# One more C product and the skip term on POOL, new operand addresses, a fourth dbx buffer

### What is the reference?

```python
def _mamba_dir(x, ip, cw, cb, xp, dw, db, alog, dpar, op):   # DI = 512, DS = 16, DCONV = 4
    xz = x @ ip
    xin, z = split(xz)
    xc = silu(causal_conv(xin, cw) + cb)
    dt, Bm, Cm = split(xc @ xp)
    delta = softplus(dt @ dw + db)
    A = -exp(alog)
    # per token t:  h = exp(delta_t * A) * h + (delta_t * xc_t) * B_t ;  y_t = sum_s h_s * C_t,s
    y = selective_scan(xc, delta, Bm, Cm, A) + xc * dpar          # the skip term
    return y * silu(z) @ op
# block: LayerNorm(forward + backward); layer: x = (block 0 + block 1) / 2 + x
```

### What was edited?

- POOL also multiplies state 11 with C; `c_wide` is loaded twice a round.
- ScalarE computes xc times the skip weight into `tmp` (slots 14 and 15), and POOL adds it to state 1's product. The diagonal weights and `begin_y` are gone, and state 0 starts `y_bank`.
- `xc`, `tmp`, `b_wide`, `fwd_in` start 2 floats after their allocation's start, `c_wide` 3, and `hs` gets a pitch of 388 floats.
- dbx has four buffers. For space, `res_in` shares `fwd_in` and is loaded later in the round, and `w_step` holds one direction with a load of its own.
- TensorE adds state 0 in slot 2, ahead of the low projection, and state 1 in slot 3; ScalarE's work beside the decays is spread over two places of a state; VectorE gates y after the third scan of state 1 and not the second.

```diff
 STAGES = 4
 
 SLOTS = 4
+APART = 2
+HS_PITCH = 388
 PARTS = (64, 0, 32)
 DT0 = 96
 NLOW = DT0 + DTR
 
...
+PE_LOW = 2
 PE_STEP = {3: (0, 1), 4: (2, 3)}
 PE_OUT = {5: 0, 6: 1}
 PE_VAR = 9
 PE_C_FIRST = range(2, 10)
+PE_X_FIRST = (1,)
...
-
-POOL_C = 1
+ACT_SKIP = {14: (0, 1), 15: (2, 3)}
+
+POOL_C = (1, 11)
 POOL_SUB, POOL_T1 = (6, 14), (8, 10)
 POOL_DELTA, POOL_DU = 11, 12
 POOL_NORM, POOL_FINAL = 13, 15
-POOL_TAPS, POOL_SKIP, POOL_ROWS = 3, 7, 11
+POOL_TAPS, POOL_ROWS = 3, 11
 
 DVE_GATE, DVE_OUT, DVE_ROWS = 1, {6: 0, 7: 1}, 9
 
 SP_OUT, SP_FWD, SP_B = 6, 8, 8
+SP_STEP, SP_RES = 9, 14
...
+        def sb_apart(name, *dims):
+            size = 1
+            for d in dims:
+                size *= d
+            flat = sb(name, [P, APART + size])[:, APART:]
+            return flat.rearrange("p (a n) -> p a n", a=dims[0]) if len(dims) == 2 else \
+                flat.rearrange("p (a b n) -> p a b n", a=dims[0], b=dims[1])
+
...
+        dbx = sb("dbx", [P, 4, MC, 1 + HALF])
+        hs = sb("hs", [P, 2, MC, HS_PITCH])[:, :, :, 0:1 + HALF]
...
+        fwd_in = sb_apart("fwd_in", KC, HALF)
+        sq = res_in = fwd_in
...
         def vector_products(s):
-            return s - 1 if s > POOL_C else s
+            return s - pool_products(s)
 
         def dbx_buffer(ch, s):
-            return dbx[:, (s + ch.half) % 3]
+            return dbx[:, s % 4]
...
+            def load_c(ch, k):
+                wait_apart(sp, pool_cmul_done, ch.g, pool_products(k), passed)
+                sp.dma_start(c_wide[:, :], b_dram[ch.half, DS + k].partition_broadcast(P)
...
+            def bring_res(ch):
+                if ch.back and ch.blk == 1:
+                    wait_apart(sp, norm_step, ch.dir, 1, passed)
                     wait_apart(sp, res_stored, ch.layer_start + CHUNKS, 0, passed)
                     sp.dma_start(res_in[:, :, :], half_of(res_dram, ch.b, ch.nh)).then_inc(res_loaded.sem, 16)
...
-                    if s == 0:
-                        load_c(cur)
+                    for n, k in enumerate(POOL_C):
+                        if s == (k - 3 if n else 0):
+                            load_c(cur, k)
                     if s + SLOTS < DS:
                         load_b(cur, s + SLOTS)
                     if prv is not None and s == SP_FWD:
                         keep_fwd(prv)
                     if s == SP_B:
                         store_b(nxt)
+                    if nn.first and s == SP_STEP:
+                        wait_apart(sp, step_made, nxt.g, MC, passed)
+                        load_w_step(nn.l, nn.st) if nn.st else load_w_step(NL - 1, 0)
+                    if prv is not None and s == SP_RES:
+                        bring_res(prv)
                     if s + SLOTS >= DS:
                         load_b(nxt, s + SLOTS - DS)
...
-            def set_skip(ch):
-                pool.wait_ge(weights_loaded.sem, weights_loaded.at(ch.stage, 16 * NW))
-                pool.wait_ge(y_added.sem, y_added.at(ch.g - 1, SKIPPED))
-                diagonal(skip_diag[:, :, :], skip[:, ch.back], MC).then_inc(skip_set.sem, 1)
+            def add_skip(ch):
+                k = POOL_C[0]
+                pool.wait_ge(skip_made.sem, skip_made.at(ch.g, MC))
+                pool.wait_ge(pool_cmul_done.sem, pool_cmul_done.at(ch.g, 1))
+                nc.gpsimd.tensor_tensor(hc[:, k % 2], hc[:, k % 2], tmp[:, :, :], ALU.add).then_inc(skip_added.sem, 1)
...
+            def times_c(ch, k):
+                pool.wait_ge(c_loaded.sem, c_loaded.at(ch.g, 16 * pool_products(k + 1)))
+                pool.wait_ge(scan_done.sem, scan_done.at(ch.g, MC * (k + 1)))
+                pool.wait_ge(y_added.sem, y_added.at(ch.g, k - 1))
+                nc.gpsimd.tensor_tensor(hc[:, k % 2], hs[:, k % 2, :, 1:], wide(c_wide[:, :]), ALU.mult
                                         ).then_inc(pool_cmul_done.sem, 1)
...
                 pool.wait_ge(du_ready.sem, du_ready.at(g, 1))
                 for s in range(DS):
                     pool.wait_ge(b_loaded[s % SLOTS].sem, b_loaded[s % SLOTS].at(g, 16 * (s // SLOTS + 1)))
-                    states = s - 2 + (cur.half == 0 and s < 2)
-                    pool.wait_ge(scan_done.sem, scan_done.at(g, MC * states))
+                    pool.wait_ge(scan_done.sem, scan_done.at(g, MC * (s - 3)))
                     nc.gpsimd.tensor_tensor(dbx_buffer(cur, s)[:, :, 1:], du[:, cur.half], wide(b_wide[:, s % SLOTS, :]), ALU.mult
                                             ).then_inc(dbx_ready.sem, 1)
-                    if s == POOL_C + 2:
-                        times_c(cur)
+                    if s - 2 in POOL_C:
+                        times_c(cur, s - 2)
+                    if s - 2 == POOL_C[0]:
+                        add_skip(cur)
...
-                if s == POOL_C:
+                if s in POOL_C:
...
             def add_state(ch, s):
-                if s == POOL_C:
-                    pe.wait_ge(pool_cmul_done.sem, pool_cmul_done.at(ch.g, 1))
+                if s == POOL_C[0]:
+                    pe.wait_ge(skip_added.sem, skip_added.at(ch.g, 1))
+                elif s in POOL_C:
+                    pe.wait_ge(pool_cmul_done.sem, pool_cmul_done.at(ch.g, pool_products(s + 1)))
                 else:
                     pe.wait_ge(cmul_done.sem, cmul_done.at(ch.g, vector_products(s + 1)))
+                if s == 0:
+                    pe.wait_ge(yg_ready.sem, yg_ready.at(ch.g, 0))
                 flat = hc[:, s % 2].rearrange("p m n -> p (m n)")
                 for c in range(0, MC * HALF, 512):
                     last = nc.tensor.matmul(y_bank[:, c:c + 512], ident[:, :], flat[:, c:c + 512],
-                                            start=False, stop=(s == DS - 1), skip_group_check=True)
-                last.then_inc(y_added.sem, 1)
-
-            def begin_y(ch):
-                pe.wait_ge(skip_set.sem, skip_set.at(ch.stage, 1))
-                pe.wait_ge(xc_ready.sem, xc_ready.at(ch.g, 1))
-                pe.wait_ge(yg_ready.sem, yg_ready.at(ch.g, 0))
-                for m in range(MC):
-                    cuts = [m * HALF] + [c for c in range(0, MC * HALF, 512) if m * HALF < c < (m + 1) * HALF] + [(m + 1) * HALF]
-                    for c0, c1 in zip(cuts, cuts[1:]):
-                        last = nc.tensor.matmul(y_bank[:, c0:c1], skip_diag[:, m, :],
-                                                xc[:, ch.half, m, c0 - m * HALF:c1 - m * HALF],
-                                                start=(c0 % 512 == 0), stop=False, skip_group_check=True)
+                                            start=(s == 0), stop=(s == DS - 1))
                 last.then_inc(y_added.sem, 1)
...
             def beside(s, cur, nxt, nn, prv):
                 if prv is not None and s in PE_OUT:
                     close(s, prv)
+                if s in PE_X_FIRST:
+                    convolve(s, nn, nxt, prv)
                 if nxt is not None:
                     prepare(s, nxt, prv)
-                convolve(s, nn, nxt, prv)
+                if s not in PE_X_FIRST:
+                    convolve(s, nn, nxt, prv)
...
                 for s in range(DS):
                     if s in PE_C_FIRST:
                         widen_c(cur, s)
+                    if s in (POOL_C[0] + 1, POOL_C[0] + 2):
+                        add_state(cur, s - 2)
                     beside(s, cur, nxt, nn, prv)
-                    if s == PE_SKIP:
-                        begin_y(cur)
                     if s not in PE_C_FIRST:
                         widen_c(cur, s)
-                    if s > 0:
+                    if s == 0 and prv is not None:
+                        add_state(prv, DS - 1)
+                    if s > POOL_C[0] + 1:
                         add_state(cur, s - 1)
-                    elif prv is not None:
-                        add_state(prv, DS - 1)
...
                 if s in ACT_CONV:
                     m = ACT_CONV[s]
                     if m == 0:
-                        act.wait_ge(y_added.sem, y_added.at(g - 2, SKIPPED))
+                        act.wait_ge(skip_made.sem, skip_made.at(g - 2, MC))
...
+            def read_step(ch, m):
+                g, half, back = ch.g, ch.half, ch.back
+                if m == 0:
+                    act.wait_ge(skip_added.sem, skip_added.at(g - 1, 1))
+                    act.wait_ge(delta_ready.sem, delta_ready.at(g, 0))
+                    act.wait_ge(weights_loaded.sem, weights_loaded.at(ch.stage, 16 * NW))
+                    act.wait_ge(a_ready.sem, a_ready.at(g - 1, 0))
+                act.wait_ge(step_made.sem, step_made.at(g, m + 1))
+                nc.scalar.activation(delta[:, half, m, :], STEP[m], ACT.Abs, bias=step_bias[:, back, m:m + 1])
+                nc.scalar.activation(tmp[:, m, :], STEP[m], ACT.Relu, bias=step_bias[:, back, m:m + 1]
+                                     ).then_inc(step_read.sem, 1)
...
+                for m in ACT_STEP.get(s, ())[:1]:
```

(110 more changed lines are left out.)

### What does the profiler show before the change?

The page is one execution under the profiler, slowest core; times in us unless marked ns, Lnnn a source line. Parts: engine busy times, 40 slices in busy tenths (PEclk is TensorE's granted clock), DMA queues, the critical chain, the costliest instruction groups (busy, mean ns, idle before and its releaser), DMA issues. The chain is left out here.

```text
span 12256.1 us, 147114 instructions
## 1 busy us (share of the span) xinstructions
PE 11274.9 (92%) x31734; PEld 5645.2 (46%) x31734; DVE 11099.0 (91%) x11556; ACT 8460.2 (69%) x16133; POOL 9688.1 (79%) x3157
## 2 busy tenths in 40 slices
PE   7999999999999999989999999999999999976899
PEld 3444444444444444444444444444444444444577
DVE  6999999999999999999999999999999999955333
ACT  6777777777777777777777777777777777731232
POOL 5888989998988999988888899998888999930000
PEclk9999999999999999999999999999999999987999
DMA  2111111111111111111111111111111111110000
GB/s 60 47 46 47 47 55 52 48 52 54 46 48 45 54 53 51 49 51 50 46 46 47 53 52 52 49 56 48 46 47 47 55 53 52 48 33 0 4 8 10
DMA packets 427594, 553.53 MB, mean 45 GB/s; under 512 B 87456, under 2 KB 407888, under 8 KB 426720
## 3 DMA queue, kind: packets, MB, share of 16 engines
q1 hardware_dynamic: 426720, 544.23, 15.0%
HBM read 493.68 MB, written 50.38 MB: 44 GB/s over the span
## 5 line engine op out<-in xcount | busy, mean ns | idle before, releaser
L570 POOL TENSOR_TENSOR dbx<-du,b_wide 128x1536 f32<-128x1536 f32 x2048 | 7038.4, 3449 | 727.7 <-DVE hs L1048 720.3
L1048 DVE TENSOR_TENSOR_SCAN hs<-a_bank,dbx 128x384 f32<-128x384 f32 (+1 forms) x7936 | 6967.5, 936 | 249.1 <-ACT a_bank L930 218.1
L930 ACT ACTIVATE a_bank<-delta,decay 128x384 f32<-128x384 f32 x7936 | 4497.8, 582 | 2262.7 <-DVE hs L1048 2223.9
L612 PE MATMUL y_bank<-hc,ident 128*128 128x512 f32 x12288 | 5650.3, 596 | 0.0
L612 PEld LDWEIGHTS y_bank<-hc,ident 128*128 128x128 f32 x12288 | 2286.2, 190 | 2517.0 <-issue 2278.0
L994 DVE TENSOR_TENSOR hc<-hs,c_bank 128x1536 f32<-128x1536 f32 x1920 | 3315.5, 1727 | 1.1 <-PE c_bank L602 0.8
L632 PE MATMUL prep_bank<-X,w_in 128*128 128x384 f32 x4144 | 1499.7, 495 | 209.9 <-DVE hs L1048 190.0
L668 PE MATMUL prep_bank<-xin,tap_diag 128*128 128x384 f32 x3120 | 1114.0, 493 | 60.5 <-ACT prep_bank L817 53.4
L632 PEld LDWEIGHTS prep_bank<-X,w_in 128*128 128x128 f32 x4144 | 749.1, 190 | 808.9 <-DVE hs L1048 274.6
L602 PE MATMUL c_bank<-bc_parts,pick 112*128 112x384 bf16 x1920 | 634.3, 330 | 396.2 <-DVE hc L994 392.5
L526 POOL TENSOR_TENSOR tmp<-tmp,du 128x1536 f32<-128x1536 f32 x258 | 889.6, 3448 | 8.6 <-ACT du L855 6.9
(11 more groups left out here) (166 smaller groups left out, 9731.7 us busy)
## 6 DMA issues: line engine op xcount, KB each, us to landing
b_wide<-bc_scratch SPq DMA_DIRECT2D x2052, 192.0 KB, 3.0
c_wide<-bc_scratch SPq DMA_DIRECT2D x128, 192.0 KB, 3.6
fwd_scratch<-fo SPq DMA_DIRECT2D x64, 384.0 KB, 2.5
fwd_in<-fwd_scratch SPq DMA_DIRECT2D x64, 384.0 KB, 3.4
res_scratch<-fo SPq DMA_DIRECT2D x32, 384.0 KB, 2.9
res_in<-res_scratch SPq DMA_DIRECT2D x32, 384.0 KB, 3.9
w_in<-in_L_conv_in_proj SPq DMA_DIRECT2D x9, 1024.0 KB, 5.6
bc_scratch<-low SPq DMA_DIRECT2D x129, 48.0 KB, 2.6
```

The source lines that it names most:

```text
L570: nc.gpsimd.tensor_tensor(dbx_buffer(cur, s)[:, :, 1:], du[:, cur.half], wide(b_wide[:, s % SLOTS, :]), ALU.mult).then_inc(dbx_ready.sem, 1)
L612: last = nc.tensor.matmul(y_bank[:, c:c + 512], ident[:, :], flat[:, c:c + 512], start=False, stop=(s == DS - 1), skip_group_check=True)
L930: return nc.scalar.activation(decay_bank(n)[:, 1:1 + HALF], delta[:, ch.half, c, :], ACT.Exp, scale=decay[:, ch.back, c, s:s + 1])
L1048: nc.vector.tensor_tensor_scan(hs[:, s % 2, c, first:], decay_bank(n)[:, first:1 + HALF], dbx_buffer(cur, s)[:, c, first:], 0.0, ALU.mult, ...
```

### How fast was the old version?

| | us |
|---|---|
| median of three runs | 12258.98 |
| profiled execution | 12257.91 |
| span of the profile | 12256.1 |
| TensorE busy (PE) | 11274.9 (92%) |
| VectorE busy (DVE) | 11099.0 (91%) |
| POOL busy | 9688.1 (79%) |
| ScalarE busy (ACT) | 8460.2 (69%) |
| POOL, dbx = du * B, 2048 operations | 7038.4 |
| VectorE, scans, 7936 records | 6967.5 |
| VectorE, C products, 1920 operations | 3315.5 |

### What was predicted before the run?

VectorE was taken to bound the rounds; 1.73 us saved less about 0.2 of new waits gave 1.53 us a round, 196 us in all. Predicted 12,060 us, range 11,975 to 12,150.

### What happened to the run time?

The edit saved 1.4% of the run time.

The changed kernel takes 12090.38 us (median of 4 runs, 12087.82 to 12095.24) beside 12258.24 us for the kernel before in the same comparison: a ratio of 0.9864, interval 0.9847 to 0.9881. That is 168 us less, in the range that was forecast (11,975 to 12,150) and 30 us above the forecast of 12,060.

A forecast was written before the change was run, and what follows sets the result against it.

The forecast's parts named there:

- VectorE sets the time of the rounds: In the 128 rounds: VectorE, busy 346.37 of 352 us, bounds them, so state 11's product leaving it saves time.
- The product was priced at its record's 1.73 us: State 11's product with C on VectorE: one operation of 1727 ns a round, 221 us at face value.
- POOL can take the work only if the new addresses speed it up: POOL's rounds: load rises from 77.6 to 84 us, over VectorE's 82.1, unless the new addresses make operations quicker.
- The estimate for that case: POOL stays at 3448 ns, reaches state 11's product about 5 us late, rounds grow some 3 us: about 12,650 us.
- POOL's new rate: POOL's operations with 8-byte offset: about 3170 ns, twenty gaining 0.28 us each, so about 78.5 us a round.
- New waits: VectorE, behind POOL coming up to 1 us late to state 11's product: about 0.2 us a round.
- Waits on dbx: VectorE's waits for POOL's dbx, 18.0 us in 47.75 rounds, nearly vanish with a fourth buffer.
- TensorE's slack: TensorE in the rounds: losing the skip matmuls opens slack but is not on the path; no saving was priced.

### Why the prediction held, and which of its terms were off

- **VectorE sets the time of the rounds, and a product less there is the gain.** Right, and the main cause of the outcome: with state 11's product alone given back to VectorE the changed kernel takes 12219.5 us in place of 12090.4, so 129 of the 168 us hang on it. The other parts together are worth 39 us: VectorE is then busy 37.5 us less than before with the same operations (11061.5 and 11099.0) and about as idle in the rounds; which part does it was not separated. The forecast laid its whole saving of 196 us on the product. That the measured 168 lies so near is partly luck: the product brought 67 us less than that, and 39 came from parts that were priced at nothing.
- **The product was priced at its record's 1.73 us, 221 us in 128 rounds.** Too high. Records of VectorE that follow each other at once overlap: a product behind a scan adds 1.64 us, and a scan 0.96 us behind a pause but 0.85 behind a scan. The 128 products are worth 213 us, and each new pause (idle time of VectorE before a scan) costs 0.1 us beyond its length. Against the kernel with the product given back, VectorE's busy time is 177 us less and not 213, mostly because there are 313 pauses more, and it is idle 49 us more: that leaves the 129, as closely as one trace of each tells it.
- **POOL can take the work only if the new addresses speed it up; otherwise the kernel becomes slower.** Right. With POOL's inputs in line again and all else as changed, dbx takes 3446 ns and the kernel 12903.9 us, 5% slower than before. The estimate for that case was 12,650 us, from a POOL that is late for state 11's product. It is late there (415 us of waits in all), but also with dbx for state 4 (182 us), behind the skip addition, and that term was missing: a round grew by 5 us and not by 3.
- **POOL's new rate was put at about 3170 ns, from the old C product, read as inputs 4 bytes apart.** This term was mis-sized: it is 2901 ns for dbx. The old product was no sample of one distance. Its `hs` rows were 385 floats long, so the first input lay 4, 8, 12 and 0 bytes past the second modulo 16 in its four rows. With all else as changed but the two inputs of each operation 4 bytes apart, operations whose second input lies 4 bytes past the first took 2904 to 2906 ns, and the one whose first input lies 4 bytes past the second took 3440. Taking 2904 ns for the rows at 8 and 12 and 3445 for those at 0 and 4, the mean is an estimate of 3175; the old product measured 3171. POOL's load came to 302.61/352 x 82.3 = 70.8 us a round, not 78.5.
- **New waits were put at 0.2 us a round, behind POOL's product of state 11.** The size was too small and the place wrong. VectorE has no wait for that product in the trace. VectorE's idle time in the rounds rose by 54 us, 0.42 a round. New are 67 us before the third scan of state 3 (ScalarE), 42 before state 4 (dbx) and 40.5 at states 12 and 13 (ScalarE); 104 us of waits for ScalarE at states 4, 6, 7, 8 and 10 went. Only those at 12 and 13 vanish when state 11's product is given back. With state 11's product gone, eight scans follow each other in 7.1 us with no product of 1.7 us between them in which ScalarE could get ahead, and 33 of the 40.5 us fall in the backward rounds, which also normalise a finished chunk on ScalarE; that this work is what delays the decays is read from the trace and was not tested. A forward round shrank from 82.5 to 80.8 us and a backward round only from 83.6 to 82.7; the product alone makes 1.4 us of the first and 0.5 of the second.
- **Waits on dbx were to vanish with a fourth buffer.** Wrong. They rose from 25 to 69 us in the whole kernel. The wait is not for a free buffer: before state 4 POOL has the product of state 1, the skip addition and dbx of state 4 to do after state 1's last scan, 3 x 2.9 = 8.7 us, and VectorE gets there in the same time (3.5 for state 2 and 5.2 for state 3). In the eight rounds where POOL also sets the tap weights it is about 3 us late. With three buffers the changed kernel takes 12089.2 us. With the skip addition cut to 4 columns the wait for dbx at state 4 falls to 2.9 us, and the time only to 12065.0 us, as half of the wait becomes one for ScalarE.
- **TensorE's slack was said to be off the path.** True of its load, not of its order. With the skip matmuls gone, state 0 starts y and must wait for the gate of the chunk before, so its addition moved from slot 1 to slot 2, ahead of the low projection. If the low projection is put ahead of it, VectorE's product of state 2 waits for the `hc` buffer in 126 rounds and the kernel takes 12282.1 us, 192 us more. So with the low projection first the whole gain is lost.

So the 28 us between the forecast saving (196) and the measured one (168) are these: VectorE's busy time in the rounds fell by 215 us and not 221 (6 us), its idle time there rose by 54 and not 25 (29 us), and against that 7 us were saved after the rounds, in the experts' part, which the change doesn't touch; their cause stays open. The 215 us are themselves 177 from the product and some 38 from the other parts.

### What carries over to other kernels?

Before work goes to an engine with idle time, list what it must do between two events of the engine that sets the pace; its idle share (7% of a round here) doesn't show the place where it comes late. When a small wait is seen, don't price it at its length. Two of the waits here were removed by experiments: half of the wait for dbx at state 4 came back in the same state as a wait for ScalarE, and the wait for ScalarE at state 3 came back whole at state 4, with a new one for TensorE beside it. Take the price of an operation from how much it moves its successor, not from its own record.

### What was not expected of the hardware?

**POOL's two-input f32 operations showed two speeds here, by where the second input lies against the first.** For 128x1536 elements, with the distance (start of the second minus start of the first) modulo 16 bytes, counted from allocations taken to start at multiples of 16:

| distance | operation | ns |
|---|---|---|
| 0 | all six, inputs in line | 3439 to 3450 |
| 4 | dbx, du, delta and skip addition, C product | 2904 to 2906 |
| 8 | dbx, and all others of the changed kernel | 2901 to 2908 |
| 12 | tmp<-tmp,du | 3440 |

The inputs were moved, and where the output lies was not varied by itself. Distance 12 rests on one operation. The Trainium skill, "GPSIMD Engine Reference", section 2.1 Instruction dispatch, explains that both inputs share one read port and takes about 2.5 cycles an element as the least for two inputs; at the 1.2 GHz that its section 1 states, that is an estimate of 3200 ns for 1536 elements. The runs differ on both sides, 2901 and 3446 ns, and the measurement decides: that floor isn't one.

**A quicker POOL with more operations did not slow VectorE.** Scans took 934 ns before and 937 after, VectorE's products 1727 and 1729, while dbx went from 3448 to 2901. By the Trainium skill, "SBUF — State Buffer", section Who interferes with whom, a VectorE instruction with at most one SBUF input, outside its two-port modes, doesn't contend with GpSimd. The scans and products here have one input in PSUM and one in SBUF, and the trace agrees.

**With less work for TensorE its clock was lower.** Stretches from 4812 to 4822 us of the kernel after (length, busy PE, PEld, DVE, ACT, POOL, granted clock, DMA share and GB/s), and the part of the same round in the kernel before:

```profile
4812.20:4815.20 3.00, 1.56 (x4) 0.68 (x4) 3.00 (x4) 2.99 (x3) 0.00 (x0) 1.00 0.06 20
4815.20:4818.70 3.50, 2.04 (x4) 1.05 (x5) 3.50 (x4) 3.03 (x5) 1.06 (x1) 0.79 0.00 0
4818.70:4822.20 3.50, 3.50 (x8) 1.50 (x7) 3.50 (x5) 2.21 (x5) 3.36 (x2) 0.72 0.00 0
```

```profile
4804.60:4807.60 3.00, 2.82 (x11) 1.65 (x11) 3.00 (x2) 2.97 (x4) 3.00 (x2) 1.00 0.29 68
4807.60:4811.10 3.50, 3.50 (x13) 1.99 (x12) 3.41 (x5) 3.02 (x6) 1.96 (x2) 1.00 0.20 61
4811.10:4814.60 3.50, 3.50 (x12) 1.82 (x11) 3.50 (x5) 1.93 (x6) 3.50 (x2) 1.00 0.01 2
```

Where the skip matmuls stood, TensorE is now idle, 2.6 us in one piece. Both rounds shown below have that piece, so the piece alone doesn't decide, and what does stays open. In the first of them the clock then falls from its upper level (2.4 GHz) to the lower (1.2), and the addition of state 0 takes 4.44 us. The timeline of the kernel after there, and of a round two later, where the clock stayed up:

```profile
4816.66 0.34 PE L631 MATMUL c_bank<-bc_parts,pick 112*128 112x384 bf16 x1 [2.60 <-DVE hc L1043]
4816.84 4.44 PE L645 MATMUL y_bank<-hc,ident 128*128 128x512 f32 x6
...
4821.11 2.75 PE L702 MATMUL prep_bank<-xc,w_low 128*112 128x384 f32 x8
...
4824.05 0.48 ACT L869 COPY low<-prep_bank 112x384 f32<-112x384 f32 x1 [2.46 <-PE prep_bank L702]
...
4825.43 2.66 DVE L1097 TENSOR_TENSOR_SCAN hs<-a_bank,dbx 128x385 f32<-128x385 f32 x3 [1.09 <-ACT a_bank L974]
```

```profile
4982.03 0.34 PE L631 MATMUL c_bank<-bc_parts,pick 112*128 112x384 bf16 x1 [2.60 <-DVE hc L1043]
4982.21 2.74 PE L645 MATMUL y_bank<-hc,ident 128*128 128x512 f32 x6
...
4984.78 2.75 PE L702 MATMUL prep_bank<-xc,w_low 128*112 128x384 f32 x8
...
4987.72 0.48 ACT L869 COPY low<-prep_bank 112x384 f32<-112x384 f32 x1 [0.76 <-PE prep_bank L702]
...
4991.96 0.96 DVE L1097 TENSOR_TENSOR_SCAN hs<-a_bank,dbx 128x385 f32<-128x385 f32 x1 [0.54 <-POOL dbx L599]
```

The clock falls so in 71 of 128 rounds (in one before), and ScalarE's copy of the low projection then starts 1.7 us later in the round. This is the 70 us before the third scan of state 3: VectorE waits there in 70 of those 71 rounds and in none of the other 57. It cost next to nothing. Over the four forward directions, rounds with the dip last 80.85 to 80.93 us on average and rounds without it 80.77 to 80.89, since without it VectorE meets the late dbx of state 4 in 56 of the 57 instead.
